# Normalised-adjacency hops with the count matrix streamed from memory and the rows kept in SBUF

**Profiler page.** The page is one execution under the profiler, slowest core; times in us unless marked ns, Lnnn a source line. Parts: engine busy times, 40 slices in busy tenths (PEclk is TensorE's granted clock), DMA queues, the critical chain, the costliest instruction groups (busy, mean ns, idle before and its releaser), DMA issues. The chain is left out here.

```text
span 3860.4 us, 62402 instructions
## 1 busy us (share of the span) xinstructions
PE 2773.3 (72%) x16126; PEld 1809.8 (47%) x16126; DVE 2074.3 (54%) x4784; ACT 667.2 (17%) x1447; POOL 1013.8 (26%) x987
## 2 busy tenths in 40 slices
PE   5488846374866553578861995089999999997767
PEld 2244435333644353245651774056565656564445
DVE  6577759866754366567741002934444444444553
ACT  5455510041100010300000221300000000000321
POOL 0000007353777537767762001100000000000000
PEclk9799977687988775899985997599999999998887
DMA  3111145222444454245547332231313131312001
GB/s 141 24 43 43 43 140 192 83 66 78 121 113 114 114 173 154 91 138 161 163 132 287 113 118 97 92 104 56 106 57 107 57 107 56 104 60 87 0 12 35
DMA packets 210809, 384.25 MB, mean 100 GB/s; under 512 B 36335, under 2 KB 159072, under 8 KB 207462
## 3 DMA queue, kind: packets, MB, share of 16 engines
q1 hardware_dynamic: 118138, 183.28, 13.8%
q0 software_dynamic: 50384, 139.33, 12.9%
q10 hardware_dynamic: 42160, 60.20, 4.4%
HBM read 271.16 MB, written 112.35 MB: 99 GB/s over the span
## 5 line engine op out<-in xcount | busy, mean ns | idle before, releaser
L2154 PE MATMUL hop_wide<-hop_hs,counts 128*128 128x512 bf16 x3125 | 1017.2, 379 | 158.3 <-DMA hop_hs<-hop_parts 158.3
L658 POOL DMA_INDIRECT gat_ring<-hx_rows,src_i x784 | 820.7, 1047 | 337.2 <-issue 232.8
L2156 PE MATMUL hop_narrow<-hop_hs,counts 128*128 128x256 bf16 x3125 | 852.4, 273 | 0.0
L2154 PEld LDWEIGHTS hop_wide<-hop_hs,counts 128*128 (+1 forms) x3125 | 306.0, 98 | 529.0 <-issue 161.4
L1507 PE MATMUL agg_acc<-agg_msg,agg_oh 128*128 x976 | 275.9, 436 | 122.7 <-DVE agg_oh L1419 122.6
L2156 PEld LDWEIGHTS hop_narrow<-hop_hs,counts 128*128 (+1 forms) x3125 | 306.0, 98 | 35.6
L2128 DVE TENSOR_SCALAR hop_h<-hop_narrow,all_dis 128x256 f32<-128x256 f32 x125 | 60.4, 483 | 475.0 <-PE hop_narrow L2156 470.5
L1507 PE MATMUL agg_acc<-gat_ring,agg_oh 128*128 x976 | 260.6, 410 | 71.1 <-DVE agg_oh L1416 68.3
L934 PE MATMUL cnt_acc<-cnt_oh 128*128 x1352 | 259.3, 335 | 63.1 <-issue 36.2
L849 DVE TENSOR_SCALAR cnt_oh<-cnt_number,cnt_column 128x1600 f16 x490 | 297.6, 639 | 8.0 <-issue 2.7
L1507 PEld LDWEIGHTS agg_acc<-agg_msg,agg_oh 128*128 128x128 f32 x976 | 197.3, 212 | 196.4 <-issue 163.4
(11 more groups left out here) (409 smaller groups left out, 3592.2 us busy)
## 6 DMA issues: line engine op xcount, KB each, us to landing
look_part<-src_low SPq DMA_DIRECT2D x28, 896.0 KB, 5.6
hop_hs<-hop_parts POOLq DMA_DIRECT2D x25, 960.0 KB, 6.0
hop_parts<-hop_parts SPq DMA_DIRECT2D x125, 192.0 KB, 1.9
counts<-count_rows ACTq DMA_DIRECT2D x5, 4000.0 KB, 38.0
exp_w<-in_L_ffn_w SPq DMA_DIRECT2D x16, 1024.0 KB, 6.7
hop_acc<-x_gcn SPq DMA_DIRECT2D x125, 128.0 KB, 2.1
x_gcn<-hop_acc SPq DMA_DIRECT2D x125, 128.0 KB, 1.8
count_rows<-cnt_out SPq DMA_DIRECT2D x34, 400.0 KB, 2.4
```

The lines of the kernel that those rows point to most:

```text
L658: pool.indirect_dma_start(out=self.ring[:, t % RING, :], out_offset=None, in_=self.g.hx_rows, in_offset=bass.IndirectOffsetOnAxis(ap=self. ...
L2154: pe.matmul(wide[bank][:, :], count, hs[:, t, 0:2 * D], start=(t == 0), stop=(t == NB - 1), skip_group_check=True)
L2156: return pe.matmul(narrow[bank], count, hs[:, t, 2 * D:3 * D], start=(t == 0), stop=(t == NB - 1), skip_group_check=True)
```

**Starting point.**

| what | before |
|---|---|
| timed executions | 3861.55, 3864.73, 3870.93 us; median 3864.73 us |
| profiled execution, span from its first to its last instruction | 3860.4 us |
| TensorE busy | 2773.3 us, 72% |
| VectorE busy | 2074.3 us, 54% |
| hops: first to last product | 2523.3 to 3544.6 us |
| products of the hops (512 columns / 256 columns) | 3125 x 379 ns / 3125 x 273 ns, overlapping |
| HBM read / written | 271.16 / 112.35 MB |

**Task.**

```python
# x: 3125 x 256 f32, 50000 edges (src, dst), dst sorted
x = x + L0_gnn(layernorm(x), edges, edge_attr)      # two attention layers
x = x + L0_ffn(layernorm(x))                        # 8 experts, top 1
x = x + L1_gnn(layernorm(x), edges)                 # the hops, below
x = x + L1_ffn(layernorm(x))                        # slice attention

def L1_gnn(x, edge_index, lin_w, lin_b):            # 5 hops
    row, col, norm = edges and self loops, norm = dis[row] * dis[col]
    xs = [x]
    for _ in range(5):
        h = segment_sum(norm[:, None] * h[col], row)   # h starts as x
        xs.append(h)
    H = stack(xs)
    return sum(sigmoid(H @ lin_w.T + lin_b) * H)
```

**Modification.** The self edges are added while the edges are counted: one or two small products for each window, with two new tables, and VectorE waits for the second iota before it makes the tables. The count matrix is no longer held in SBUF; each hop reads it again in 13 loads of two block columns (the last of one), [128, 25, 256] float16 from rows of 6400 bytes, in three buffers. The pieces stay in SBUF, in two buffers that the hops take in turn, and so do the running sums, from the combining stage to the end of the program. The hops are written out without loops, with four PSUM bank pairs, and the last hop makes no pieces.

```diff
+        link(dve.tensor_copy(self.own_src[:, :], g.ident[:, 0:WIN]))
+        for half in range(2):
+            link(dve.tensor_scalar(self.own_dst[:, half, :], self.half16[:, :], self.lane[:, 0:1], 0.5 * half, ALU.subtract,
+                                   ALU.is_equal))
         link(dve.scalar_tensor_tensor(self.key[:, 0:ET], upper, 0.5, g.dst_f[:, :], ALU.mult, ALU.add))
 
...
             return mm
 
+        def self_edges(i, w):
+
+            half, column = divmod(w * WIN, HALF)
+            for n in range(column // self.COLS, (column + WIN - 1) // self.COLS + 1):
+                lo, hi = max(column, n * self.COLS), min(column + WIN, (n + 1) * self.COLS)
+                pe.matmul(whole[i][:, n, lo - n * self.COLS:hi - n * self.COLS], self.own_dst[:, half, :],
+                          self.own_src[:, lo - column:hi - column], start=False, stop=False, skip_group_check=True)
+
         first = self.bound(pe, windows[0])
         for w in windows:
             i = self.bank_set[w]
             pe.wait_ge(self.read[i], after(self.turn[w]))
             edge_products(i, True)
+            self_edges(i, w)
             last = self.bound(pe, w + 1)
             with pe.Fori(first, last + 1) as p:
                 slot = (p + w) % 2
...
                 pool.iota(c.number[:, :], pattern=[[1, HALF]], base=-HALF // 2, channel_multiplier=0,
                           allow_small_or_imprecise_dtypes=True).then_inc(numbered, 1)
+                pool.iota(c.lane[:, :], pattern=[[0, 1]], base=0, channel_multiplier=1,
+                          allow_small_or_imprecise_dtypes=True).then_inc(numbered, 1)
 
             @block.vector
             def _(dve):
+                dve.wait_ge(numbered, after(2))
                 c.tables_on_vector(dve, Linked(dve, linked), upper[:, :])
                 dve.sem_inc(ready, 1)
-                dve.wait_ge(numbered, after(1))
...
-LOADS = 5
-
-
-def load_counts(eng, g):
-
-    part = NB // LOADS
-    for c, sem in enumerate(g.counts_came):
-        eng.dma_start(g.counts[:, c * part:(c + 1) * part, :].rearrange("p b (a n) -> p b a n", a=2),
-                      g.count_rows.rearrange("(b p a) n -> p b a n", p=P, a=2)[:, c * part:(c + 1) * part, :, :]
...
-def count_themselves(dve, g):
-
-    for b in range(NB):
-        if b % (NB // LOADS) == 0:
-            dve.wait_ge(g.counts_came[b // (NB // LOADS)], after(16))
-        own = g.counts[:, b, b * P:(b + 1) * P]
-        last = dve.tensor_tensor(own, own, g.ident[:, :], ALU.add).then_inc(g.themselves, 1)
-    dve.wait_ge(g.themselves, after(NB))
...
 
             @block.scalar
             def _(act):
-                load_counts(act, g)
                 act.wait_ge(shifted, after(1))
...
                         dve.wait_ge(d_chunk, after(KF * (e + 1)))
                         dve.tensor_tensor(y[:, q, :], down[q][:, 0:D], b2[:, :], ALU.add).then_inc(d_read, 1)
-                count_themselves(dve, g)
...
         s = Space(nc, ctx, "cst0")
-        x = s.sb("x", [P, NB, D])
+        x, first = g.x_sum, g.pieces[0]
...
                 sp.dma_start(w[:, :], across(io["L1_gnn_lin_w"].rearrange("a n -> (a n)"), D)).then_inc(given, 16)
                 sp.dma_start(bias[:, :], across(io["L1_gnn_lin_b"], 1)).then_inc(given, 16)
-                for b in range(NB):
-                    sp.wait_ge(parted, after(b + 1))
-                    sp.dma_start(hop_parts(g, 0, b), split[b % TURN][:, :, :].rearrange("p n d -> p (n d)")
-                                 ).then_inc(kept[b % TURN], 16)
-                    if b:
-                        sp.wait_ge(added, after(b))
-                        sp.dma_start(g.x_gcn[(b - 1) * P:b * P, :], x[:, b - 1, :]).then_inc(saved, 16)
-                sp.wait_ge(added, after(NB))
...
-                for i in range(TURN):
-                    sp.wait_ge(kept[i], after(16 * len(range(i, NB, TURN))))
-                sp.wait_ge(saved, after(16 * NB))
 
...
                 dot_of(0)
                 for b in range(NB):
-                    high, mid, low = (split[b % TURN][:, n, :] for n in range(3))
+                    high, mid, low = (first[:, b, n * D:(n + 1) * D] for n in range(3))
...
                     dve.tensor_tensor(low, left, mid, ALU.subtract).then_inc(parted, 1)
                 gated_sum(NB - 1)
...
                     if b >= TURN:
                         act.wait_ge(added, after(b - TURN + 1))
-                        act.wait_ge(kept[b % TURN], after(16 * (b // TURN)))
...
-                    act.activation(split[b % TURN][:, 0, :], h[b % TURN], ACT.Copy,
-                                   scale=g.dis[:, b:b + 1]).then_inc(top, 1)
+                    act.activation(first[:, b, 0:D], h[b % TURN], ACT.Copy, scale=g.dis[:, b:b + 1]).then_inc(top, 1)
                 gate_of(NB - 1)
...
 def hops(nc, g, io):
 
+
+
+    LOADS = -(-NB // 2)
+    STAGES, BANKS, TURN = 3, 4, 2
     CHUNK = 5
...
+    ALL = HOPS * NB
     with ExitStack() as ctx:
         s = Space(nc, ctx, "hop")
...
+        columns = [s.sb(f"columns{i}", [P, NB, 2 * P], F16) for i in range(STAGES)]
+        w, bias, junk = s.sb("w", [P, D]), s.sb("bias", [P, 1]), s.sb("junk", [P, D])
+        h, rest = [s.sb(f"h{i}", [P, D]) for i in range(TURN)], s.sb("rest", [P, D])
+        dot, gate = s.sb("dot", [P, TURN]), s.sb("gate", [P, TURN])
+        wide, slim = ([s.ps(f"{n}{i}") for i in range(BANKS)] for n in ("wide", "narrow"))
+        given, linked, came = s.sem("given"), s.sem("linked"), [s.sem(f"came{i}") for i in range(STAGES)]
+        summed, read, dotted, gated, split = (s.sem(n) for n in ("summed", "read", "dotted", "gated", "split"))
+        counts = g.count_rows.rearrange("(t p a) n -> p t (a n)", p=P, a=2)
 
         with s.block() as block:
...
             @block.sync
             def _(sp):
...
+                for n in range(HOPS * LOADS):
+                    k, j = divmod(n, LOADS)
+                    if n >= STAGES:
+                        ko, jo = divmod(n - STAGES, LOADS)
+                        sp.wait_ge(summed, after(ko * NB + min(2 * jo + 2, NB)))
+                    lo, hi = 2 * j * P, min(2 * j + 2, NB) * P
+                    sp.dma_start(columns[n % STAGES][:, :, 0:hi - lo], counts[:, :, lo:hi]).then_inc(came[n % STAGES], 16)
+                    if not n:
+                        sp.dma_start(w[:, :], across(io["L1_gnn_lin_w"].rearrange("a n -> (a n)"), D)).then_inc(given, 16)
+                        sp.dma_start(bias[:, :], across(io["L1_gnn_lin_b"], 1)).then_inc(given, 16)
+
+            @block.scalar
+            def _(act):
+                act.wait_ge(given, after(32))
+                for m in range(ALL):
+                    act.wait_ge(dotted, after(m + 1))
+                    act.activation(gate[:, m % TURN:m % TURN + 1], dot[:, m % TURN:m % TURN + 1], ACT.Sigmoid,
+                                   bias=bias[:, 0:1]).then_inc(gated, 1)
+
+            @block.tensor
+            def _(pe):
+                for m in range(ALL):
+                    k, b = divmod(m, NB)
+                    n = k * LOADS + b // 2
+                    if b % 2 == 0:
+                        pe.wait_ge(came[n % STAGES], after(16 * (n // STAGES + 1)))
+                    if m >= BANKS:
+                        pe.wait_ge(read, after(m - BANKS + 1))
+                    for t in range(NB):
+                        if k and not b and t % CHUNK == 0:
+                            pe.wait_ge(split, after((k - 1) * NB + t + CHUNK))
+                        count = columns[n % STAGES][:, t, b % 2 * P:(b % 2 + 1) * P]
+                        rows = g.pieces[k % 2]
+                        pe.matmul(wide[m % BANKS][:, :], count, rows[:, t, 0:2 * D], start=(t == 0), stop=(t == NB - 1))
+                        mm = pe.matmul(slim[m % BANKS][:, 0:D], count, rows[:, t, 2 * D:3 * D], start=(t == 0),
+                                       stop=(t == NB - 1))
+                    mm.then_inc(summed, 1)
 
             @block.vector
             def _(dve):
...
+                link = Linked(dve, linked)
+                dve.wait_ge(given, after(32))
+                for m in range(ALL):
+                    k, b = divmod(m, NB)
+                    i, dis, following = m % TURN, g.dis[:, b:b + 1], g.pieces[(k + 1) % 2]
+                    bank, now = wide[m % BANKS], h[m % TURN][:, :]
+                    dve.wait_ge(summed, after(m + 1))
+                    link(dve.tensor_scalar(now, slim[m % BANKS][:, 0:D], dis, None, ALU.mult))
+                    for n in (1, 0):
+                        link(dve.scalar_tensor_tensor(now, bank[:, n * D:(n + 1) * D], dis, now, ALU.mult, ALU.add))
+                    dve.sem_inc(read, 1)
+                    link(dve.tensor_tensor_reduce(junk[:, :], now, w[:, :], 1.0, 0.0, ALU.mult, ALU.add, dot[:, i:i + 1]))
+                    dve.sem_inc(dotted, 1)
+                    if k < HOPS - 1:
```

(128 more changed lines are left out.)

74 lines of the change are left out of this document (2 added, 72 removed).

**Predicted.** TensorE was taken to bound the hops, with the larger gain elsewhere. The terms 38 + 8 + 9 + 3 - 3 - 3 = 52, plus 3 us of store waits, gave 55 us less: 3810 us, range 3785 to 3845.

**After the run.** New time over old: 0.9828, so faster.

The changed kernel takes 3799.19 us (median of 4 executions, 3796.06 to 3800.55) against 3865.61 us of the kernel before (median of 4 on the same chips: the three of the table before and one of 3866.49 us): a ratio of 0.9828, 95% interval 0.9814 to 0.9842. That is 66 us less, where 55 were forecast and 3785 to 3845 us was the range.

A forecast was written before the change was run, and what follows sets the result against it.

The forecast's parts named there:

- Hops are TensorE's, 3 us to gain: In the hops, TensorE alone sets the end; streaming can hide transfers but saves only the hop boundaries, about 3 us.
- Routing, 38 us: In routing, the count load goes: 25 us saved from its issue ahead of the exponential, 13 us from the weight folding.
- Combining stage, 8 us and 3 us of store waits: In combining, about half of ScalarE's 16.3 us wait for piece stores returns, 8 us; the sum adds 3 us of store waits.
- End of the hops, 8 to 10 us: After the last hop, keeping the sums avoids their store, landing and reload before the first statistics: 8 to 10 us shorter.
- Self edges, 3 us lost: In the edge counting, VectorE's wait for the new table and its operations add about 3 us.
- First column load, 3 us lost: At the start of the hops, the first count slice costs about what the hop boundaries save, 3 us.
- The way to a slower kernel: In the hops, 512-byte pieces taking 95 ns make TensorE wait: hops 17% longer, about 3980 us; chance of slower 0.08.

**Why the prediction was right.**

The forecast was 55 us, and 66 were measured (3865.6 to 3799.2 us). The main cause is the one it named first: the 20 MB load of the count matrix is gone from routing, which shrank from 89.7 to 49.4 us, 40 of the 63 us between the two profiled executions. With that load alone put back into the changed kernel it took 3841.7 us, 42.6 us more. With the load alone taken out of routing and spread over the experts' stage, the kernel before took 3824.7 us, ratio 0.990, with all its reloads and stores.

- **Hops are TensorE's, 3 us to gain: right.** The prediction read 1159 products in 188 us at the full clock and concluded that streaming could only hide transfers. The hops went from 1021.0 to 1017.6 us, read in the pair of traces.
- **Routing, 38 us: the sum came out by luck, the parts are wrong.** Routing gave 40.4 us. Two chains of work run through it: the exponential, the slot numbers and GpSimd's scatter of the rows to the experts; and TensorE's folding of the weights of the last layer, behind SyncE's small weight loads. The prediction took 25 us from the exponential waiting behind the load's 28.6 us of issue, and 13 us from the weight folding. With the exponential alone put ahead of the load the kernel took 3864.6 us, ratio 1.0002. The chains run side by side, and their gains do not add. The scatter ended at 2100 us and the folding's last store was issued at 2115 us, so the folding set the end. The folding moves 54 us forward in the changed kernel, and then the scatter, itself 26 us earlier, sets the end. Those 26 us are not the exponential's alone: put ahead of the load by itself, it moved the scatter's end 11 us, since the rows came late beside the counts. The right sum takes the later of the two new ends: the scatter's last issue ends at 2074.5 us, the folding's at 2061.7, and the experts' first load follows at 2079.8.
- **Why the folding was late.** It started at 2099.8 us before, 69.5 us into routing with or without the exponential first. The five issues of row loads ahead of its small weight loads held SyncE's queue for 23.9 us instead of 4.3, two of the small loads for 11.5 and 11.6 us instead of 1.8 and 0.6, and the last small load was issued at 2084.9 us; after the change it is issued at 2039.2 us. The stalled issue is not the whole of it: with the exponential first, that load was issued 44 us into routing instead of 55, and the folding began no earlier. In both traces it begins right behind the last piece of the counts (2098.0 us and 2099.8; with the exponential first 2096.4 and 2097.0), so it was the drain of the 20 MB that it waited for.
- **Why the loads were slow.** The DMA engines that all queues run over were full: a DMA share of 0.95 and 372 GB/s in the kernel before between 2028 and 2100 us, 0.43 and 145 GB/s in the routing of the changed kernel. When the count load was issued only after routing's own loads, routing was short (53.0 us), but the experts' first small load then took 20.8 us instead of 2.6; the kernel took 3846.1 us, 20 us less than before and not 40. The Trainium skill, "DMA: Bandwidth & Descriptors", section "Queues, rings and completion order", says that each DMA engine takes turns between the queues that have work for it, a whole packet at a time; a small load beside a deep queue is therefore slowed rather than shut out. The trace agrees: the 1024 pieces of 32 bytes of the small load start between 2085.8 and 2101.9 us, about one for one with 1017 pieces of 6400 bytes of the big one, and it is waited for eight times longer than without it. Why the issuing queue itself stalls is not shown by any run.
- **Combining stage, 8 us and 3 us of store waits: right (11.45 us in the traces).** With the stores alone put back the changed kernel took 3807.3 us, 8.1 us more, and the stage 136.1 us instead of 127.0; the other 2.4 us of the 138.5 before are not isolated. ScalarE had waited for stores of its three piece buffers, and VectorE 6.1 us for ScalarE where it now waits 0.8.
- **End of the hops, 8 to 10 us: right (8.2 us).** The sums need no store, landing and reload, and the last hop makes no pieces. This is read in the pair of traces; no run puts either back.
- **Self edges, 3 us lost: not confirmed, and not excluded.** In the traces of before and after, the first product of the counting comes 1.3 us later behind the start of the iota, and 38 small products lengthen 328.5 us by 0.5 us; routing starts 0.25 us later. With the self edges alone in the kernel before, the ratio was 1.0002 (0.9993 to 1.0011, which is up to 4 us more), and in that trace the counting took 2.4 us longer than before. The first vector operation takes 1.32 us when it runs beside GpSimd's iota, 0.23 us behind it, so most of the wait for the iota was already being paid. The Trainium skill, "SBUF — State Buffer", section "SBUF: two separate sides", says that a port pair shared by VectorE and GpSimd is an exclusive lock, which a VectorE operation takes only in its two-port modes or, against a GpSimd operation that reads SBUF, with two inputs there. The trace agrees with a block, as the vector operation ends 0.07 us behind the iota (155.46 and 155.39 us); in which mode it ran is not shown.
- **First column load, 3 us lost: 1.3 us.** The first product follows its issue by 8.2 us; the five piece loads that it replaces also took 6.9 us from first issue to first product.
- **The way to a slower kernel** was a stream that costs 95 ns for each 512-byte piece on an engine. The figure of 72 ns that this leaned on was the queue's busy time divided by packets of 1550 bytes on average. Packets of 1024 bytes of that same queue took 52 ns, those of 1536 bytes 68 ns. A piece of 512 bytes took 32 ns in the changed kernel, and 33 ns with three times the traffic at full DMA engines. With twice the traffic the kernel took 3804.4 us, with two buffers instead of three 3798.1 us: the stream needs less than half of what the engines give (a DMA share of 0.40), and one pair of blocks of lead.

The measured 66 us are 11 more than the sum. The profiled pair shows 63: 2.4 of the surplus over the forecast come from routing, about 3 from the stretch ahead of routing, where the self edges were to cost 3 us and the pair shows 0.25, 1.7 from the first load, and the rest is spread over smaller terms of both signs. The last 3 us lie within the spread of the executions (3861.6 to 3870.9 us before): by its span of 3860.4 us the profiled execution of the kernel before is most likely its fastest, 4 us under the median.

**What to carry to other kernels.**

When a change removes a transfer, look first at the stages that ran beside it, not at the stage that used the data: a bulk load put in early "because the queue is free" delayed the small loads behind and beside it, and cost 40 us here while its data was not needed for another 340 us (2030 to 2370 us). Where two chains end a stage, a gain on one is worth nothing until the other moves; forecast the later of the two new ends, not the sum of the gains. A matrix that is read at the pace of a TensorE-bound loop needs no room for the whole of it on chip: two buffers were enough, but with a single one the kernel took 4465.9 us, 667 more, so the lead must be there.

**What the runs showed of the hardware that was not expected.**

- Pieces of 512 bytes from rows 6400 bytes apart cost 33 ns each on an engine at full load (253 GB/s over 16 engines), and 32 ns at a DMA share of 0.40. In the kernel before, packets of 1024 bytes took 52 ns and those of 8192 bytes 333 ns, so a mean over a queue (72 ns at 1550 bytes) is no price for smaller ones.
- Beside the 20 MB load the issues themselves stood still: SyncE's queue spent 11.6 us on the issue of one small weight load, and 0.6 us without it.
- In the kernel with a single buffer, where TensorE waits 8.2 us for each load, the waits were 525 us of the 671 that the hops grew by. The other 145 us, 2.2 us for each of 65 loads, came with the lower granted clock behind the waits: 500 of 3125 pairs of products took 0.64 us, at a granted clock of 0.50 (1.2 GHz) where one such stretch was read, instead of 0.33 us at 1.00 (2.4 GHz).
- 6250 products written out without a loop cost TensorE nothing that can be seen: 0.163 us each, as with the loop. The profile's instruction queue q8 moved 1.59 MB instead of 0.82.
- The same vector operation on a 128x128 table took 1.32 us beside GpSimd's iota, in all four traces that have it there, and 0.23 us behind it, in the other ten.
